# Later q/k passes on GpSimd, a router and second LayerNorm that start one head later, and small VectorE steps with one operand in PSUM

## The chip, the core and the metric

One core of a Trainium2 chip runs the whole kernel. The number that counts is the device time of one launch in microseconds (us); the kernel before takes 1414.42 us, the median of three runs (1410.4 to 1419.2). Five engines work in parallel, each through its own queue in order: TensorE (PE), VectorE (DVE), ScalarE (ACT), GpSimd (POOL) and SyncE (SP, here for DMAs alone). They meet only at semaphores.

## What is computed

One transformer block with adaptive LayerNorm over 8 batches of 512 tokens of width 128, 16 heads of 64:

```
h = layernorm(x) * (1 + ca) + sa
x = x + ga * attention(h)            # q, k normed per head; tanh soft clamp at 50; softmax; @ Wo
h = layernorm(x) * (1 + cb) + sb
x = x + gb * (shared_mlp(h) + routed(h))

# the router, per token: 16 experts in 4 groups
scores = sigmoid(h @ Wr);  sc = scores + e_bias
group score = sum of the two largest sc of a group; keep 2 groups, zero the others
tidx = top 4 of the masked sc (ties to the lower index)
weights = scores[tidx] / (their sum + 1e-20) * 2.5
```

## The kernel before, in words

The work is one software pipeline over 128 heads. A **slot** is `slot(b, h)`: for head h of batch b every engine runs its own list of steps, written out by hand, and the lists of all slots follow one another without a barrier. The batches -1, 0, 1, 6 and 7 are unrolled, 2 to 5 run in a loop with the same order. `s = 16 b + h` counts slots. In what follows "slot 13" is h = 13 of a batch.

What belongs to head h is spread over slots. Its q and k are projected in slot h-12 (PE), squared and scaled by gamma in slot h-11 (POOL), normed and split into two fp16 parts in slot h-7 (POOL), transposed in slot h-5 (PE) and copied into `QK` (ACT). The scores come in slot h-1 (PE), tanh (ACT), exp (ACT, the second half in slot h), then `ph` (fp16 of the probabilities, POOL) and `pl` (the rest, DVE) in slot h, and the product with V in slot h+1 (PE).

The order inside a slot, as far as it matters here:

- PE: eight transposes of `qks` into `M6` (L647; they wait for `qlo_rdy` of head h+5 and for `Vl` of the slot before), scores first half (L613, L614), a `down` matmul (L841), q/k projection (L590 to L592 into `M6`), `gate_up` of a feed-forward tile, scores second half, V projection, `spread` (L798), the 48 matmuls of `values(h-1)` (L628 to L630), in odd slots four transposes of a pair of heads, then `late`.
- ACT: tanh of the tile, the copy `QK<-M` (L499, waits for the transposes), exp of the second half of head h (L489), the copy `qk<-M` (L508), tanh, `Vh` (L530), tanh, exp of the first half of head h+1.
- POOL: `sq` (L427), `gam` (L431), `ph` (L438, waits for the exp), in slot 3 a split of `hQ` and in slot 5 one of `h2` (L446, L450), then the three q/k passes: the norm `qk<-qk,hn` (L457), the high part (L462) and the low part (L466), which signals `qlo_rdy`.
- DVE: the sums `ss` (L990), `Vl` (L1001), `hj` (L1015), `pl` (L1019), `rd` and `O_sb` (L1030, L1032), and in between, at the places p = 0 to 7 of `between`, the small steps: the reciprocal roots by Newton's method (`inverse_root`) for the q/k norms of four heads (slots 0, 4, 8, 12), for the next batch's first LayerNorm, for LN2 in slot 3, and the router (`route`).

Behind attention runs the feed-forward of the batch before, tile by tile: `FFN0 = 6` says that tile 0 is in slot 6 and tile 8 in slot 14. Ahead of it: the output projection into `ACC` in slots 0 to 2, LN2 in slot 3, its transposes `x2` (PE into `M7`, in slot 4 ahead of `values`), `h2T` and the router's exp (ACT, slot 4), the split of `h2` and the router (slots 5 and 6). PE waits for `x1_rdy` (L939) before `x2`.

Of the kernel before, what the change touches and what calls it, by code (L numbers as in the profile page):

```python
# [29 lines left out]
ALU = mybir.AluOpType  # L30
# [31 lines left out]
FFN0 = 6  # L62
VEC_STEPS = 147
# [3 lines left out]
def block_kernel(nc, x, wqkv, wo, wg, wu, wd, wr, gq, gk, nw, ebias, cT, wmod, out):  # L67
    ctx = ExitStack()
    with ctx:
# [43 lines left out]
        hn = sb("hn", [P, NW])  # L113
# [25 lines left out]
        ex = sb("ex", [P, NT, E])  # L139
        sco = sb("sco", [P, NT, E])  # L140
# [4 lines left out]
        gm = sb("gm", [P, NT, NG])  # L145
        top = sb("top", [P, NT, 8])
        sel = sb("sel", [P, NT, E])
        eq = sb("eq", [P, 3, NT, 2 * E])
        need = sb("need", [P, NT])
        cmb = sb("cmb", [P, NT, E])  # L150
# [23 lines left out]
        C16 = ACC[:, :].bitcast(F16)  # L174

# [13 lines left out]
        with nc.Block() as block:  # L189
# [13 lines left out]
            def _(pool):  # L203
# [25 lines left out]
            def _(dve):  # L229
# [7 lines left out]
                dve.wait_ge(built, 12)  # L237
# [149 lines left out]
        with nc.Block() as block:  # L387
# [25 lines left out]
            def _(pool):  # L413
                def slot(b, h):
# [32 lines left out]
                    if h == 5 and batch(b - 1):  # L447
# [3 lines left out]
                    if live(b, h, 7):  # L451

                        par, t, a = ((h + 7) // GH) % 2, (h + 7) % NT, s + 7
                        pool.wait_ge(hn_rdy, (GROUPS * b + (h + 7) // GH) + 1)
                        pool.wait_ge(kg_d, a + 1)
                        v = qk[:, par, t].rearrange("p r (h d) -> p (r h) d", d=DH)
                        nc.gpsimd.tensor_tensor(v, v, hn[:, t * 2 * GH:(t + 1) * 2 * GH].unsqueeze(2)  # L457
                                                .to_broadcast((P, 2 * GH, DH)), ALU.mult).then_inc(qn_d, 1)
# [7 lines left out]
                        nc.gpsimd.tensor_tensor(qks[:, (h + 7) % 2, :, 1, :],  # L466
                                                qk[:, par, t].rearrange("p r (h d) -> p (r h) d", d=DH),
                                                qks[:, (h + 7) % 2, :, 0, :], ALU.subtract).then_inc(qlo_rdy, 1)
# [3 lines left out]
            def _(act):  # L472
# [18 lines left out]
                def slot(b, h):  # L491
# [9 lines left out]
                    exponential(b, h, 1)  # L501
                    if live(b, h, 12):
# [15 lines left out]
                    if h == 5 and batch(c):  # L518
# [17 lines left out]
                    if h == 4 and batch(c):  # L536

                        act.wait_ge(x2_ps, b)
                        nc.scalar.activation(h2T[:], M7[:], ACT.Identity, scale=modC[:, 4:5],
                                             bias=modC[:, 3:4]).then_inc(h2_rdy, 1)  # L540
# [15 lines left out]
                    if batch(c) and h == 4:  # L556
                        act.wait_ge(lg_ps, b)
                        nc.scalar.activation(ex[:].rearrange("p t e -> p (t e)"), ACC[:, 0:NT * E], ACT.Exp,
# [26 lines left out]
            def _(pe):  # L585
# [47 lines left out]
                def slot(b, h):  # L633
# [27 lines left out]
                    if batch(c) and 2 <= tile <= NJ:  # L661
                        down(b, tile - 1)
                    if h == FFN0 + 1 and batch(c):

# [5 lines left out]
                    if h == 2 and batch(c):  # L670
                        output_projection(b, 6, PAIRS)
# [39 lines left out]
                    if h == 4 and batch(c):  # L711

                        pe.wait_ge(x1_rdy, NT * b)
                        if live(b, h, -4):
                            pe.wait_ge(ot_rdy, PAIRS * b + 1)
                        transpose4(M7, lambda t: xh[:, t, :]).then_inc(x2_ps, 1)
# [20 lines left out]
                def before_pair(b, h):  # L737

                    c = b - 1
                    if h == 1:  # L740
                        pe.wait_ge(ot_rdy, PAIRS * b - 1)
                        if batch(b - 2):
                            pe.wait_ge(out_rdy, b - 1)
# [5 lines left out]
                    elif batch(c) and h == FFN0 + 1:  # L749
                        pe.wait_ge(hj_rdy, (NJ - 1) * c + 1)  # L750
                    elif batch(c) and h < HEADS - 1:
                        pe.wait_ge(hj_rdy, (NJ - 1) * c + h - FFN0)
                    elif h == HEADS - 1 and batch(c):
                        pe.wait_ge(hj_rdy, (NJ - 1) * c + NJ - 1)
# [45 lines left out]
                def late(b, h):  # L800
                    c = b - 1
                    if h == 0 and batch(b - 2):

                        pe.wait_ge(yT_rdy, b - 1)
                        if live(b, h, -3):
                            pe.wait_ge(ot_rdy, PAIRS * b - 1)
                        transpose4(M7, lambda t: aT[:, t * P:(t + 1) * P]).then_inc(y_ps, 1)
                    if not batch(c):
                        return
                    if h == 0:  # L810
                        if first(c):
                            pe.wait_ge(ld_wo, 16)
                        output_projection(b, 0, 3)
                    if h == 1:
                        output_projection(b, 3, 6)
# [4 lines left out]
                    if h == 4:  # L820

                        if first(c):
                            pe.wait_ge(ld_wr, 16)
                        pe.wait_ge(h2_rdy, b)
                        for t in range(NT):
                            last = mm(ACC[:, t * E:(t + 1) * E], h2T[:, t * P:(t + 1) * P], wr_sb[:],
                                      start=True, stop=True)
                        last.then_inc(lg_ps, 1)
# [489 lines left out]
```

## Time and profile before

| what | value |
| --- | --- |
| median of three runs | 1414.42 us |
| span of the profiled execution | 1408.9 us |
| granted TensorE clock, mean | 0.910 |
| busy: DVE / PE / POOL / ACT | 1156.9 / 1053.4 / 990.1 / 859.5 us |
| `pl` of head 0 of batch 0, of head 15 of batch 7 | starts at 86.0 / 1347.8 us |
| `pl` of the first head of batches 1 to 7 | 223.1, 386.3, 551.0, 714.7, 881.5, 1045.8, 1216.2 us |
| DVE, the 15 router steps with two inputs in SBUF (L1214 to L1260, L1277) | 81.9 us in all, x8 each |
| DVE, the other LN2 steps on 4 columns: L916, L918, L924, L936 | 0.54, 0.65, 0.36, 0.70 us in the mean |

No engine is busy all the time, so the page must be read by waits and by single slots. `pl` of each head is one instruction on DVE; from one to the next in batch 3 it takes 8.3, 10.1, 9.7, 14.4, 11.1, 12.0, 8.3, 12.5, 8.5, 8.8, 7.8, 13.7, 9.0, 8.5, 7.7 and 13.2 us for h = 0 to 15. A row of the trace gives start, length, engine, line, operation and operands, and in brackets how long the engine sat idle just before and who released it. An instruction that is held by something inside the engine is not idle but long: its own length grows.

### The profile page before, as it was taken

What the parts mean: (1) busy time and instruction counts of PE and PEld (TensorE: products, weight loads), DVE (VectorE), ACT (ScalarE), POOL (GpSimd) and SP (SyncE); (2) the same over time, 40 slices, a digit from 0 to 9 for tenths busy, and PEclk for the clock granted to TensorE, in tenths of its full rate; (3) what the DMA queues carried; (4) which work ended last, traced back from release to release, by engine and by line L of the source; (5) the groups of instructions that cost most, each with busy time, mean ns of one, the idle gap of its engine ahead of it and who ended that gap; (6) DMA issues with size and microseconds to landing.
All of it is one profiled execution on the core that took longest, in us unless ns stands there. A gap on an engine that the chain in (4) does not pass through costs nothing. (4 is left out here: it accounts for less than half of the span.)

```text
span 1408.9 us, 29317 instructions
## 1 busy us (share of the span) xinstructions
PE 1053.4 (75%) x10662; PEld 745.3 (53%) x10662; DVE 1156.9 (82%) x2125; ACT 859.5 (61%) x1172; POOL 990.1 (70%) x773
## 2 busy tenths in 40 slices
PE   3567778578786887778786778868877688777867
PEld 2444455466555664556554565546645466455544
DVE  5877789998789878998879987998879888688656
ACT  1477886556765766667656667657655576566621
POOL 2687888758986778778777688867778667775210
PEclk9989999889998999999998999989988899889988
DMA  4010001000010001000010000100010000000000
GB/s 166 5 34 16 16 17 31 16 1 17 16 39 16 17 12 30 16 16 17 17 40 16 2 16 19 39 16 17 3 30 16 16 16 17 19 13 16 16 16 7
DMA packets 19675, 30.43 MB, mean 22 GB/s; under 512 B 2112, under 2 KB 14400, under 8 KB 19392
## 3 DMA queue, kind: packets, MB, share of 16 engines
q1 hardware_dynamic: 19520, 28.40, 7.3%
q8 instruction: 92, 1.51, 0.5%
q14 instruction: 63, 0.52, 0.1%
HBM read 9.52 MB, written 2.10 MB: 8 GB/s over the span
## 5 line engine op out<-in xcount | busy, mean ns | idle before, releaser
L438 POOL TENSOR_SCALAR ph<-pr 128x2048 f16<-128x2048 f32 x128 | 248.2, 1939 | 260.1 <-ACT pr L489 259.8
L1019 DVE TENSOR_TENSOR pl<-pr,ph 128x2048 f16<-128x2048 f32 x128 | 316.7, 2474 | 4.2 <-POOL ph L438 4.2
L489 ACT ACTIVATE pr<-pr 128x1024 f32<-128x1024 f32 x256 | 270.4, 1057 | 0.0
L480 ACT ACTIVATE pr<-S 128x1024 f32<-128x1024 f32 x256 | 261.3, 1024 | 4.5 <-DVE pl L1019 4.5
L628 PE MATMUL O<-Vh,ph 128*128 128x65 f16 x2048 | 224.0, 203 | 3.3 <-DVE O_sb L1032 3.3
L629 PE MATMUL O<-Vl,ph 128*128 128x64 f16 x2048 | 223.0, 201 | 0.0
L630 PE MATMUL O<-Vh,pl 128*128 128x65 f16 x2048 | 222.7, 202 | 0.0
L466 POOL TENSOR_TENSOR qks<-qk,qks 128x512 f16<-128x512 f32 x128 | 210.2, 1642 | 10.7
L613 PE MATMUL S<-QK 128*128 128x512 f16 x512 | 206.9, 404 | 1.7 <-DMA KS<-QK 1.7
L614 PE MATMUL S<-QK,KS 128*128 128x512 f16 x512 | 204.3, 399 | 0.0
L628 PEld LDWEIGHTS O<-Vh,ph 128*128 128x128 f16 x2048 | 199.9, 103 | 7.8 <-DVE pl L1019 4.3
L629 PEld LDWEIGHTS O<-Vl,ph 128*128 128x128 f16 x2048 | 201.3, 104 | 4.8 <-issue 1.4
L499 ACT ACTIVATE QK<-M 128x1024 f16<-128x1024 f16 x128 | 130.9, 1023 | 118.1 <-PE M L647 115.7
L630 PEld LDWEIGHTS O<-Vh,pl 128*128 128x128 f16 x2048 | 200.7, 103 | 0.0
L457 POOL TENSOR_TENSOR qk<-qk,hn 128x512 f32<-128x512 f32 x128 | 140.1, 1095 | 13.8 <-DVE hn L1115 13.3
L462 POOL TENSOR_SCALAR qks<-qk 128x512 f16<-128x512 f32 x128 | 130.3, 1018 | 25.3 <-POOL qk L457 19.4
L427 POOL TENSOR_TENSOR sq<-qk 128x512 f32<-128x512 f32 x101 | 135.9, 1345 | 9.8 <-DVE ss L990 9.8
L572 ACT ACTIVATE xh<-M 128x256 f32<-128x256 f32 x126 | 48.4, 384 | 150.8 <-PE M L592 145.5
L647 PE MATMUL M<-ident,qks 128*128 128x128 f16 x1024 | 83.8, 228 | 65.8 <-DVE Vl L1001 52.4
L990 DVE TENSOR_REDUCE ss<-sq 128x8 f32<-128x512 f32 x128 | 87.0, 680 | 55.0 <-POOL sq L427 52.4
L431 POOL TENSOR_TENSOR qk<-qk,gam 128x256 f32<-128x256 f32 x128 | 110.3, 862 | 22.5 <-ACT sq L513 7.4
L647 PEld LDWEIGHTS M<-ident,qks 128*128 128x128 f16 x1024 | 67.5, 103 | 85.9 <-issue 56.4
(202 smaller groups left out, 2475.4 us busy)
## 6 DMA issues: line engine op xcount, KB each, us to landing
KS<-QK SPq DMA_DIRECT2D x64, 256.0 KB, 3.6
x_in<-in_x SPq DMA_DIRECT2D x8, 256.0 KB, 2.9
x<-in_x SPq DMA_DIRECT2D x8, 256.0 KB, 3.5
out<-hb SPq DMA_DIRECT2D x8, 256.0 KB, 2.6
pr<-in_wqkv SPq DMA_DIRECT2D x1, 1536.0 KB, 7.0
OT<-in_wg SPq DMA_DIRECT2D x1, 576.0 KB, 10.9
OT<-in_wu SPq DMA_DIRECT2D x1, 576.0 KB, 11.8
wd_sb<-in_wd SPq DMA_DIRECT2D x1, 576.0 KB, 12.8
```

Of the source, the lines that this page charges most:

```text
L438: nc.gpsimd.tensor_scalar(ph[:, h % 2].rearrange("p a q -> p (a q)"), pr[:, h % 2].rearrange("p a q -> p (a q)"), 1.0, 0.0, ALU.mult, ALU. ...
L457: nc.gpsimd.tensor_tensor(v, v, hn[:, t * 2 * GH:(t + 1) * 2 * GH].unsqueeze(2) .to_broadcast((P, 2 * GH, DH)), ALU.mult).then_inc(qn_d, 1)
L466: nc.gpsimd.tensor_tensor(qks[:, (h + 7) % 2, :, 1, :], qk[:, par, t].rearrange("p r (h d) -> p (r h) d", d=DH), qks[:, (h + 7) % 2, :, 0, ...
L480: nc.scalar.activation(pr[:, k, 2 * u:2 * u + 2, :], S[u][:], ACT.Tanh, scale=QSCALE * QSCALE / SOFTCLAMP).then_inc(tanh_d, 1)
L489: nc.scalar.activation(half, half, ACT.Exp, scale=SOFTCLAMP * DH ** -0.5).then_inc(exp_d, 1)
L613: mm(S[u][:, a, :], QK[:, 1, r, ks], QK[:, 0, r, :], start=True, stop=False)
L614: last = mm(S[u][:, a, :], KS[:, r, ks], QK[:, 0, r, :], start=False, stop=True)
L628: mm(o, ph[:, k % 2, t, qs], Vh[:, t, k, :], start=(t == 0), stop=False)
L629: mm(o[:, 0:DH], ph[:, k % 2, t, qs], Vl[:, t, k, :], start=False, stop=False)
L630: last = mm(o, pl[:, k % 2, t, qs], Vh[:, t, k, :], start=False, stop=(t == NT - 1))
L647: last = nc.tensor.transpose(T16[:, n, :], qks[:, (h + 5) % 2, n].rearrange("p a d -> p (a d)"), ident16[:])
L1019: V.tensor_tensor(pl[:, h % 2], pr[:, h % 2], ph[:, h % 2], ALU.subtract).then_inc(plo_rdy, 1)
```

## The change

1. GpSimd's three q/k passes work on head h+6 in slot h, not h+7. PE still transposes head h+5 in slot h. `hn` gets two buffers.
2. `FFN0` is 7: tile 0 in slot 7, tile 8 in slot 15, its last `down` in slot 0 of the next batch. The output's transposes and sum move to slot 1, the output projection to slots 1 and 2 (four pairs each).
3. `x2` moves behind `values` in slot 4 (into `late`), `h2T`, the router's matmul and exp to slot 5, the router's steps and the splits of `h2` to slots 6 and 7.
4. The steps of LN2 and of the router keep one operand in the PSUM bank `ACC`. The running count of ties is one `tensor_tensor_scan` over 64 columns with a 0/1 mask `seg` in place of four shifted adds. In all, DVE has 146 counted steps a batch, not 147.

```diff
-FFN0 = 6
+FFN0 = 7
...
-                    if live(b, h, 7):
+                    if live(b, h, 6):
...
-                        if live(b, h, 5):
-                            hold(pool, t_ps, s + 5 + 1)
-                        nc.gpsimd.tensor_scalar(qks[:, (h + 7) % 2, :, 0, :],
+                        if live(b, h, 4):
+                            hold(pool, t_ps, s + 4 + 1)
+                        nc.gpsimd.tensor_scalar(qks[:, (h + 6) % 2, :, 0, :],
...
-                    X, Y, T = nx[:, cols], ny[:, cols], nt_[:, cols]
+                    X, Y, T = (n2x, ny[:, cols], n2t) if cols == LN2 else (nx[:, cols], ny[:, cols], nt_[:, cols])
...
-                            done(v.scalar_tensor_tensor(T, Y, -0.5, Y, ALU.mult, ALU.mult))
+                            done(v.scalar_tensor_tensor(T, X, -0.5, Y, ALU.mult, ALU.mult))
...
-                        done(V.tensor_tensor(sel[:], scb[:], fourth, ALU.is_gt))
-                        done(V.tensor_tensor(tie[:, :, now], scb[:], fourth, ALU.is_equal))
+                        done(V.tensor_tensor(sel[:], scb_p, fourth, ALU.is_gt))
+                        done(V.tensor_tensor(tie_p, scb_p, fourth, ALU.is_equal))
...
+                        done(V.tensor_tensor_scan(run_p.rearrange("p t e -> p (t e)"),
+                                                  seg[:].rearrange("p t e -> p (t e)"),
+                                                  tie_p.rearrange("p t e -> p (t e)"), 0.0, ALU.mult, ALU.add))
```

On POOL, at the start of the pipeline, before: `gam` for five heads, then the three passes of head 0 (L457, L462, L466).

```order
L446 TENSOR_TENSOR hQ1<-aux,hj 128x512 [waits hQ_up]
L431 TENSOR_TENSOR qk<-qk,gam 128x256 [waits sqa_d,gam_rdy,qk_ev]
L431 TENSOR_TENSOR qk<-qk,gam 128x256 [waits sqa_d,qk_ev] x4
L457 TENSOR_TENSOR qk<-qk,hn 128x512 [waits kg_d,hn_rdy]
L462 TENSOR_SCALAR qks<-qk 128x8x64 [waits qn_d]
L466 TENSOR_TENSOR qks<-qk,qks 128x8x64 [waits qhi_d]
```

The same place now.

```order
L456 TENSOR_TENSOR hQ1<-aux,hj 128x512 [waits hQ_up]
L441 TENSOR_TENSOR qk<-qk,gam 128x256 [waits sqa_d,gam_rdy,qk_ev]
L441 TENSOR_TENSOR qk<-qk,gam 128x256 [waits sqa_d,qk_ev] x5
L467 TENSOR_TENSOR qk<-qk,hn 128x512 [waits kg_d,hn_rdy]
L472 TENSOR_SCALAR qks<-qk 128x8x64 [waits qn_d]
L476 TENSOR_TENSOR qks<-qk,qks 128x8x64 [waits qhi_d]
```

One `gam` more stands ahead of the first passes: from here on each slot's passes serve a head that is one nearer to its transposes. The pattern of a slot is otherwise the same.

On PE in slot 4, before: the V projection ends, then the transposes of `xh` for LN2, then `values`.

```order
L590 MATMUL M6<-wqkv_sb0,hV0 128x256
L591 MATMUL M6<-wqkv_sb1,hV0 128x256
L592 MATMUL M6<-wqkv_sb0,hV1 128x256
L599 MATMUL M7<-ident,xh 128x128 x4
L628 MATMUL O<-Vh,ph 128x65
```

Now they stand between the last matmul of `values` in slot 4 and the transposes of slot 5.

```order
L638 MATMUL O<-Vh,ph 128x65
L639 MATMUL O<-Vl,ph 128x64
L640 MATMUL O<-Vh,pl 128x65
L609 MATMUL M7<-ident,xh 128x128 x4
L657 MATMUL M6<-ident16,qks 128x128 x8
L623 MATMUL S0<-QK 128x512
```

The 48 matmuls of `values` no longer stand behind LN2; the next slot's q/k transposes do.

On DVE, the middle of the router between two `pl`, before (slots 5 and 6).

```order
L1245 TENSOR_TENSOR sel<-scb,top 128x64
L1246 TENSOR_TENSOR eq<-scb,top 128x4x16
L1030 RECIPROCAL rd<-O 128x4
L1032 TENSOR_TENSOR O_sb<-O,rd 128x4x64
L1250 TENSOR_REDUCE need<-sel 128x4
L1251 TENSOR_TENSOR eq<-eq 128x4x16
L1252 TENSOR_TENSOR eq<-eq 128x4x16
```

The same steps now (slots 6 and 7).

```order
L1252 TENSOR_TENSOR sel<-ACC,top 128x64
L1253 TENSOR_TENSOR ACC<-ACC,top 128x64
L1053 SCALAR_TENSOR_TENSOR xh<-xh,M7 128x256
L1059 SCALAR_TENSOR_TENSOR hj<-xh,M7 128x256
L996 TENSOR_REDUCE ss<-sq 128x8
L1256 TENSOR_REDUCE need<-sel 128x4
L1257 SCALAR_TENSOR_TENSOR ACC<-seg,ACC 128x64
L1261 TENSOR_TENSOR runs<-ACC,need 128x64
```

`O_sb` now comes ahead of `sel`, the comparisons read PSUM and SBUF, and the scan (printed as L1257) stands for the shifted adds.

## Rows read from the trace of the kernel before

**Rows 1.** Waits: waiting, line, waited for, us in total, times, longest.

```profile
PE M L599 <- DVE xh L939: 52.7, 9, 8.2
...
POOL qk L457 <- DVE hn L1115: 13.3, 10, 4.3
...
PE M L647 <- POOL qks L466: 3.4, 3, 1.7
```

**Rows 2.** Timeline of PE, batch 3: the q/k transposes of single slots.

```profile
647.00 0.61 PE L647 MATMUL M<-ident,qks 128*128 128x128 f16 x8
...
655.82 0.62 PE L647 MATMUL M<-ident,qks 128*128 128x128 f16 x8
...
678.75 0.62 PE L647 MATMUL M<-ident,qks 128*128 128x128 f16 x8
...
686.02 0.61 PE L647 MATMUL M<-ident,qks 128*128 128x128 f16 x8
```

**Rows 3.** Timeline of ACT, slot 13 of batch 3.

```profile
679.41 1.02 ACT L499 ACTIVATE QK<-M 128x1024 f16<-128x1024 f16 x1
680.33 1.05 ACT L489 ACTIVATE pr<-pr 128x1024 f32<-128x1024 f32 x1
```

**Rows 4.** Timeline of POOL, slots 13 and 14 of batch 3.

```profile
681.67 1.90 POOL L438 TENSOR_SCALAR ph<-pr 128x2048 f16<-128x2048 f32 x1 [5.98 <-ACT pr L489]
683.53 1.04 POOL L457 TENSOR_TENSOR qk<-qk,hn 128x512 f32<-128x512 f32 x1
684.87 0.62 POOL L462 TENSOR_SCALAR qks<-qk 128x512 f16<-128x512 f32 x1 [0.29 <-POOL qk L457]
685.57 3.08 POOL L466 TENSOR_TENSOR qks<-qk,qks 128x512 f16<-128x512 f32 x1
688.61 1.04 POOL L427 TENSOR_TENSOR sq<-qk 128x512 f32<-128x512 f32 x1
689.73 0.74 POOL L431 TENSOR_TENSOR qk<-qk,gam 128x256 f32<-128x256 f32 x1
```

**Rows 5.** Timeline of DVE, slot 13 of batch 3.

```profile
685.28 2.34 DVE L1019 TENSOR_TENSOR pl<-pr,ph 128x2048 f16<-128x2048 f32 x1
```

**Rows 6.** Timeline of POOL: the third q/k pass of slots 15, 3, 7, 10, 11, 15.

```profile
541.13 1.16 POOL L466 TENSOR_TENSOR qks<-qk,qks 128x512 f16<-128x512 f32 x1
...
579.30 3.14 POOL L466 TENSOR_TENSOR qks<-qk,qks 128x512 f16<-128x512 f32 x1
...
624.04 1.16 POOL L466 TENSOR_TENSOR qks<-qk,qks 128x512 f16<-128x512 f32 x1
...
655.38 3.08 POOL L466 TENSOR_TENSOR qks<-qk,qks 128x512 f16<-128x512 f32 x1
...
665.84 1.16 POOL L466 TENSOR_TENSOR qks<-qk,qks 128x512 f16<-128x512 f32 x1
...
704.80 1.16 POOL L466 TENSOR_TENSOR qks<-qk,qks 128x512 f16<-128x512 f32 x1
```

**Rows 7.** Groups by line and shape, DVE: busy us, mean ns, then idle before.

```profile
L1030 DVE RECIPROCAL rd<-O 128x4 f32<-128x4 f32 x128 | 22.0, 172 | 1.2 <-PE O L630 1.2
L922 DVE TENSOR_TENSOR nt_<-nt_,nx 128x4 f32<-128x4 f32 x30 | 17.7, 591 | 1.0
L920 DVE SCALAR_TENSOR_TENSOR nt_<-ny 128x4 f32<-128x4 f32 x30 | 17.4, 579 | 0.8
L1246 DVE TENSOR_TENSOR eq<-scb,top 128x64 f32<-128x64 f32 x8 | 11.2, 1403 | 0.0
...
L1272 DVE RECIPROCAL need<-need 128x4 f32<-128x4 f32 x8 | 1.4, 172 | 0.0
```

**Rows 8.** Timeline of PE, batch 0: the transposes of slots 11 and 12.

```profile
171.58 0.61 PE L647 MATMUL M<-ident,qks 128*128 128x128 f16 x8
178.21 0.61 PE L647 MATMUL M<-ident,qks 128*128 128x128 f16 x8
```

**Rows 9.** The third q/k pass of slot 11 on POOL, same stretch.

```profile
181.51 1.16 POOL L466 TENSOR_TENSOR qks<-qk,qks 128x512 f16<-128x512 f32 x1
```

More of the change, by code:

```diff
@@ L501, in slot @@
                     exponential(b, h, 1)
+                    if h == 5 and batch(c):
+                        act.wait_ge(x2_ps, b)
+                        nc.scalar.activation(h2T[:], M7[:], ACT.Identity, scale=modC[:, 4:5],
+                                             bias=modC[:, 3:4]).then_inc(h2_rdy, 1)
                     if live(b, h, 12):
@@ L517, in slot @@
                         nc.scalar.activation(hQ[0][:], upQ, ACT.Copy).then_inc(hQ_hi, 1)
-                    if h == 5 and batch(c):
+                    if h == FFN0 - 1 and batch(c):
                         act.wait_ge(h2_up, b)
@@ L662, in slot @@
                         down(b, tile - 1)
+                    if h == 0 and batch(b - 2) and not (isinstance(b, int) and b > NB):
+                        down(b - 1, NJ - 1)
+                    if h == 1 and batch(b - 2):
+                        pe.wait_ge(yT_rdy, b - 1)
+                        transpose4(ACC, lambda t: aT[:, t * P:(t + 1) * P]).then_inc(y_ps, 1)
                     if h == FFN0 + 1 and batch(c):
@@ L710, in slot @@
                             part(wqkv_sb, g, slice(2 * GW, 3 * GW))).then_inc(v_ps, 1)
[L711 to L716, printed above, removed]
+                    if h == 5 and batch(c):
+                        if first(c):
+                            pe.wait_ge(ld_wr, 16)
+                        pe.wait_ge(h2_rdy, b)
+                        for t in range(NT):
+                            last = mm(ACC[:, t * E:(t + 1) * E], h2T[:, t * P:(t + 1) * P], wr_sb[:],
+                                      start=True, stop=True)
+                        last.then_inc(lg_ps, 1)
                     if ffn and tile == 0:
@@ L820, in late @@
                     if h == 4:
[L822 to L828, printed above, removed]
+                        pe.wait_ge(x1_rdy, NT * b)
+                        if live(b, h, -4):
+                            pe.wait_ge(ot_rdy, PAIRS * b + 1)
+                        transpose4(M7, lambda t: xh[:, t, :]).then_inc(x2_ps, 1)
                     if h == FFN0 + 1:
@@ L1231, in route @@
-                        done(settled().tensor_tensor(b4[:, :, :, 1], b4[:, :, :, 1],
+                        done(V.tensor_tensor(e4, other, own, ALU.is_equal))
+                        done(settled().tensor_tensor(b4[:, :, :, 1], e4,
                                                      lt[:].unsqueeze(1).to_broadcast((P, NT, NG, NG)), ALU.mult))
-                    if step == 4:
+                    if step == 5:
                         done(settled().tensor_reduce(gm[:].rearrange("p t g -> p (t g)"),
```

166 lines of the change are left out of this document (77 added, 89 removed).

## The prediction

> **What bounds the kernel now.** I read the engine table first: DVE is busy for 1157 of 1409 us, PE for 1053, POOL for 990, so none alone sets the end. Then the starts of `pl`: a batch takes about 164.5 us, with long slots (12 to 14 us) after h = 3, 7, 11 and 15 and short ones (7.7 to 8.8 us) among the rest. The long ones hold the Newton steps of four heads' norms on DVE; the ones after h = 3 to 5 hold LN2 and the router. Then the groups by shape [rows 7]: a DVE step on 4 columns takes 172 ns when nothing holds it (L1030), but the two LN2 forms with two inputs in SBUF take 591 and 579 ns in the mean, and the tie comparison L1246 1403 ns. They are not idle, they are held, and the timeline shows a POOL pass beside each. The other direction is as strong: the third q/k pass on POOL takes 1.16 us, and 3.08 us when `pl` runs [rows 4 to 6]. So DVE and POOL share something that only one of them can use at a time. Last the waits: PE stands 52.7 us for `x1` in slot 4, 6.6 us a batch [rows 1].
>
> **The light slot in detail.** Slot 13 of batch 3, counted from T, the start of its q/k transposes at 678.75 [rows 2]. ACT copies `QK` at T + 0.66 and takes the exp at T + 1.58 [rows 3]. POOL makes `ph` at T + 2.92, the passes at + 4.78, + 6.12 and + 6.82, and ends the third at 688.65, T + 9.90 [rows 4], because `pl` came at T + 6.53 and held it [rows 5]. The next transposes start at 686.02, T + 7.27 [rows 2], 2.63 us **before** that third pass ends. Today they may: they use a head whose passes ended a slot earlier. In slot 10 it is T = 647.00, third pass ended at 658.46, next T at 655.82 [rows 2, 6]: 11.46 against 8.82. In batch 0 the transposes of slot 12 start at 178.21, the passes of slot 11 end at 182.67 [rows 8, 9].
>
> **The change, part by part.**
>
> *Passes one head later.* PE in slot h then needs what POOL makes in slot h-1. That closes a ring which was open: transposes, `QK` copy, exp, `ph`, three passes, next transposes. Its length is the pitch of a light slot, and POOL can no longer lag behind and catch up in a long slot. From the rows above: 0.66 + 0.92 + 1.34 to the start of `ph`, 1.86 to the first pass, 1.34 and 0.70 to the third, 1.16 for it, 0.05 to PE: 8.0 us if `pl` never comes between. But `pl` needs 2.3 us of the shared resource in every slot. POOL's own six steps are 1.90 + 1.04 + 0.62 + 1.16 + 1.04 + 0.74 = 6.5 us [rows 4, 6], and of the ring only about 1.1 us (from the end of `gam` to the exp) is free for it. So if `pl` comes behind the third pass it pushes `sq`, and `ph` moves from T + 2.9 to T + 4.15: 9.3 us. If it comes between passes: 8.0 + 2.2 = 10.2. In even feed-forward slots `ph` stands at T + 4.4 in slot 10, since ACT's first tanh waits for a `gate_up` that PE runs behind the transposes, and the passes end at T + 11.46. If the two cases alternate in such a pair it is 8.05 + 11.5, 9.8 us each; if `pl` always comes between, 10.2 and 11.5, 10.85 each. I take 10.0 as the mean over all 12 light slots of a batch: nearer the slots of [rows 2, 4], where `pl` comes between, than 9.3. Bounds 9.3 and 10.85.
>
> A group of four slots, from the third pass of slot 4k + 3 to the next such one, takes 40.15, 42.76, 41.80 and 38.96 us in batch 3 (ends at 542.29, 582.44, 625.20, 667.00, 705.96) [rows 6]. The last splits into 11.75 for the long slot (667.00 to T of slot 13) and 27.2 for three light ones. With the ring it is 11.75 + 3 x 10.0 = 41.75. The long slot is DVE's Newton chain, which starts from the `sq` behind that third pass, and it stays. So slots 12 to 15: +2.8. Slots 8 to 11: 0, plus 1.0 because the router's last steps and the `cT` copy now stand in front of and in slot 8's Newton steps: +1.0. Slots 0 to 3: 41.75 + 1.3 (the `hQ` split lies between `ph` and the passes, inside the ring) - 40.15: +2.9. What the later `hn` copy could save is small: POOL waits 13.3 us for it in the whole run [rows 1].
>
> *LN2 and router steps in PSUM, the scan.* Two LN2 forms lose 0.42 and 0.41 us each, three times a batch: 2.5 us. The other four LN2 lines lose 0.37, 0.48, 3 x 0.19 and 0.53 over the same 0.17 (the table of the profile), 1.9 us: 4.4. In the router L1246 alone loses 1.2; the fifteen steps with two SBUF inputs take 81.9 / 8 = 10.2 us a batch, and unheld, at 0.22 (a guess between 0.17 for 4 columns and 0.62 for L462's 512), 3.3: they lose 7. So at most 11.5 us of DVE a batch (4.4 + 7). The scan replaces four adds of about 0.22 us unheld; no row shows a scan, its bounds are 0.17 us (a 4-column step, L1030) and 2.34 us (`pl`, 2048 columns [rows 5]); 64 columns are near the first, so 0.2 to 0.4 us: part of the same gain. A PSUM operand I cost at nothing: L1030 reads PSUM and takes 172 ns, L1272 does the same operation on 4 columns in SBUF in 172 ns [rows 7]. The Trainium skill (VectorE: DVE Perf Modes, section The TRN2 errata) gives a PSUM source 120 fixed cycles where an SBUF source has 58; by that rule about 30 steps would each cost 65 ns more, an estimate of 2 us a batch and 16 us in all. The trace does not agree: the two rows are equal.
>
> *`x2` behind `values`, attention to feed-forward one head wider.* PE's 6.6 us stall in slot 4 goes; behind `x2` now stand slot 5's transposes, but LN2 ends earlier. The router leaves slots 5 and 6 for 6 and 7; slot 4 and 5 become light, and in 6 and 7 `pl` is late (DVE is full), so it falls behind the third pass (9.3). What of the 11.5 us reaches the end is limited by the ring: 42.76 can only fall to about 41.75 + 1.3 (the `h2` split) - 4.5 = 38.5, **-4.2** a batch. Feed-forward tile 8 in slot 15 adds some 2.4 us of DVE and 2 of PE to a slot that now waits for POOL anyway: nothing, and 2 us a batch if that cover is gone. The output's transposes in slot 1 likewise.
>
> **Sum.** Per batch 2.8 + 1.0 + 2.9 - 4.2 = +2.5 us, times 7 (batches 1 to 7): +17. Batch 0 takes 137.1 us (`pl` at 86.0 and 223.1), four groups of 34.3; it has no `sq` on POOL, but `pl` comes with the end of `ph`, so the ring is 10.0 there too: 4 x 10.0 - 34.3 = +5.7 a group, +23. Against this profile's own 1408.9: 1449. The median of the runs shown is 5.5 above that span: **1454 us**. With 9.3 the same sum gives -6.0 a batch, +12 for batch 0, in all -30: 1384. With 10.85 (and 10.2 in batch 0): +12.7 a batch, +26: 1529. So half a microsecond of the ring is worth some 45 us.
>
> **The rivals.**
>
> *A, faster: the ring does not bind, the freed steps do.* Behind the long slots the transposes come well after the passes they will need (673.9 would be enough for the 678.75 of [rows 2]: 667.00 + 6.9, the length of six POOL steps and their gaps). If PE's wait is taken up by slack that I miss, light slots keep 8.4 us, and what is gained is LN2's 4.5 and most of the router in slots 3 to 7, some 9 us a batch: 1414 - 72 = 1342; with a ring at 9.3, 1384. It decides if the mean light slot stays under 9.6 us. [...]
>
> *B, no change.* Ring at 9.6 to 9.8: the loss of the light slots and the gain of slots 3 to 7 cancel: 1405 to 1435. `pl` comes behind the third pass in half of the slots.
>
> *C, more than I say.* `pl` between passes in every slot and a full slot 15: 1530.
>
> **How the numbers follow.** My forecast (ring at 9.8 to 10.4) and C together 0.62, B 0.15, A 0.23. The range 8 times in 10: 1370 (half of A is left out) to 1510 (most of C is). A measurement of this kernel can't tell less than about 1% (14 us) from no change. Faster by over 1% 0.24, within 1% 0.14, slower 0.62.
>
> **What the profile after would show.** PE's transposes of `qks` waiting for POOL's third pass: 3.4 us now [rows 1], over 100 us then, spread over most light slots, and the distance from transposes to transposes there 9.3 to 10.5 us. LN2's and the router's steps near 0.2 us. No wait of PE for `xh` of LN2. Batch 0 longer by about 20 us. I am wrong if that wait stays below 30 us, if `pl` keeps falling behind the third pass, or if the long slots shrink too.

## The result and the profile after

The kernel after takes **1480.1 us** (median of four runs, 1478.5 to 1484.2), the kernel before 1412.4 beside it (1409.8 to 1419.2): 4.8% slower, ratio 1.0483 with a 95% interval of 1.0444 to 1.0522. The span of its profiled execution is 1478.9 us against 1408.9, at a mean granted TensorE clock of 0.887 against 0.910.

Busy time on the page of after: us, share of the span, instructions.

```profile
PE 1095.8 (74%) x10662; PEld 764.3 (52%) x10662; DVE 1077.2 (73%) x2117; ACT 858.6 (58%) x1172; POOL 1013.3 (69%) x774
```

DVE is busy for 80 us **less** than before and the kernel is 70 us longer. Shares of busy time say nothing here. The waits of after do (waiting, line, waited for, us in total, times, longest). The new lines are: q/k transposes L657, `QK` L509, exp L499, `ph` L448, passes L467, L472 and L476, `pl` L1025, `cT` copy L1207.

```profile
POOL ph L448 <- ACT pr L499: 319.3, 111, 9.1
ACT QK L509 <- PE M L657: 197.1, 73, 6.8
PE M L657 <- POOL qks L476: 187.1, 70, 5.5
...
PE M L813 <- DVE cT_sb L1207: 23.9, 7, 4.3
...
PE M L609 <- DVE xh L945: 13.9, 2, 8.2
```

The three top rows are one ring seen from three places: PE waits for POOL's third pass, ACT for PE's transposes, POOL for ACT's exp. The wait of PE was 3.4 us in [rows 1]. ACT and POOL waited in these places before, too (POOL 259.8 us for the exp); what is new is that PE waits for the third pass. The wait for LN2, 52.7 us in nine places in [rows 1], is left at two, the start of the program and its tail. The fourth row was 3.4 us in six places before and comes back below.

The third pass itself is no longer than it was. This is its group before; in after its mean is 1616 ns.

```profile
L466 POOL TENSOR_TENSOR qks<-qk,qks 128x512 f16<-128x512 f32 x128 | 210.2, 1642 | 10.7
```

It was held as much before, when PE did not wait for it.

DVE by line and shape in after: busy us, mean ns, idle before.

```profile
L928 DVE TENSOR_TENSOR nt_<-nt_,ny 128x36 f32<-128x36 f32 x42 | 27.8, 663 | 1.4
...
L1036 DVE RECIPROCAL rd<-O 128x4 f32<-128x4 f32 x128 | 22.0, 172 | 1.2 <-PE O L640 1.2
...
L928 DVE TENSOR_TENSOR ACC<-ACC,ny 128x4 f32<-128x4 f32 x24 | 4.1, 170 | 0.8
L926 DVE SCALAR_TENSOR_TENSOR ACC<-ACC,ny 128x4 f32<-128x4 f32 x24 | 4.0, 166 | 0.6
...
L1257 DVE TENSOR_TENSOR_SCAN ACC<-seg,ACC 128x64 f32<-128x64 f32 x8 | 2.3, 285 | 0.0
...
L1253 DVE TENSOR_TENSOR ACC<-ACC,top 128x64 f32<-128x64 f32 x8 | 1.8, 222 | 0.0
...
L1272 DVE RECIPROCAL wsum<-ACC 128x4 f32<-128x4 f32 x8 | 1.4, 172 | 0.0
```

Beside [rows 7]: the LN2 forms fall from 591 and 579 ns to 170 and 166, the tie comparison from 1403 to 222, and a reciprocal that reads PSUM takes 172 ns like one that reads SBUF. The scan takes 285 ns. The Newton steps of the norms still have two operands in SBUF and are still held (663 ns).

Steps with one input were held as well: of the LN2 lines in the table of the profile, L936 took 702 ns, L918 647 and L916 540. In after the same step with its output in PSUM takes 166 ns (`ACC<-mv`, L942) and beside it the one that stays in SBUF 485 (`nx<-mv`).

**Where the 70 us are.** From the `pl` of head 0 to the next batch's, in us (batch 7: to its last `pl`). Batches 2 to 5 run in the loop. The experiments in the lower rows are told below.

| batch | 0 | 1 | 2 | 3 | 4 | 5 | 6 | 7 |
| --- | --- | --- | --- | --- | --- | --- | --- | --- |
| before | 137.1 | 163.2 | 164.7 | 163.6 | 166.9 | 164.3 | 170.3 | 131.6 |
| after | 151.2 | 162.3 | 179.2 | 180.8 | 178.4 | 180.0 | 166.4 | 134.0 |
| after, `pl` kept behind (`e3_pl_behind`) | 144.4 | 162.1 | 171.0 | 170.7 | 170.9 | 167.1 | 166.8 | 128.4 |
| after, no loop (`e4_after_unrolled`) | 152.0 | 163.3 | 167.2 | 167.3 | 167.2 | 167.3 | 167.7 | 133.9 |
| before, no loop (`e5_before_unrolled`) | 137.4 | 164.3 | 170.2 | 170.7 | 170.7 | 170.6 | 173.1 | 131.1 |
| passes back (`e1_passes_back`) | 137.2 | 158.9 | 162.8 | 163.8 | 163.8 | 163.2 | 159.5 | 124.9 |

The loss sits in batch 0 (+14.1) and in the loop (59 us in four batches). Batches 1 and 6, with the same order on every engine but written out, are 1 and 4 us **shorter** than before (part of this is that batch 6 of before, at 170.3, is slower than its loop). A look at slot 13, a light one, shows what differs in after. In the loop (batch 3), timelines of PE, POOL and DVE:

```profile
714.68 0.62 PE L657 MATMUL M<-ident,qks 128*128 128x128 f16 x8
724.62 1.03 PE L657 MATMUL M<-ident,qks 128*128 128x128 f16 x8 [2.53 <-POOL qks L476]
```

```profile
717.60 1.90 POOL L448 TENSOR_SCALAR ph<-pr 128x2048 f16<-128x2048 f32 x1 [4.73 <-ACT pr L499]
719.46 1.04 POOL L467 TENSOR_TENSOR qk<-qk,hn 128x512 f32<-128x512 f32 x1
720.80 0.62 POOL L472 TENSOR_SCALAR qks<-qk 128x512 f16<-128x512 f32 x1 [0.29 <-POOL qk L467]
721.50 3.07 POOL L476 TENSOR_TENSOR qks<-qk,qks 128x512 f16<-128x512 f32 x1
```

```profile
721.18 2.37 DVE L1025 TENSOR_TENSOR pl<-pr,ph 128x2048 f16<-128x2048 f32 x1
```

`pl` starts at T + 6.50 and the third pass 0.32 us behind it, at T + 6.82. The pass takes 3.07 us instead of 1.16 and ends 1.02 us behind `pl`. PE, which now needs it, starts at T + 9.94. The same slot in batch 6, written out, where T is 1247.16:

```profile
1251.74 1.04 POOL L467 TENSOR_TENSOR qk<-qk,hn 128x512 f32<-128x512 f32 x1
1252.87 0.62 POOL L472 TENSOR_SCALAR qks<-qk 128x512 f16<-128x512 f32 x1
1253.57 1.16 POOL L476 TENSOR_TENSOR qks<-qk,qks 128x512 f16<-128x512 f32 x1
1254.68 3.09 POOL L437 TENSOR_TENSOR sq<-qk 128x512 f32<-128x512 f32 x1
```

Here the exp releases `ph` 0.2 us sooner (T + 2.71) and the second pass follows the first after 0.09 us instead of 0.29. The third pass starts at T + 6.41, 0.1 us ahead of `pl` (T + 6.51), takes 1.16 us, and PE starts at T + 7.62. What is held now is `pl` (3.20 us) and `sq`, for which no step of the ring waits. **Some 0.4 us in the start of one instruction decide over 2.3 us of a slot.** Slots 10 and 14 of the loop show the same: 10.0 us where the third pass starts 0.1 us or more ahead of `pl`, 12.0 to 12.2 where it starts level with it or behind.

A held pass has a second effect, on TensorE's clock. In the fence above PE's next transposes take 1.03 us instead of 0.62. PE had stood idle for 2.53 us, and from 724.6 to 727.6 the granted clock is 0.50, the lower of its two levels (1.2 GHz against 2.4), after 1.00 up to 721.4. In this slot `ph` starts at T + 5.00; in slot 14 of the same order written out, where the transposes take 0.62 us, at T + 4.23. Of the 64 groups of transposes in batches 2 to 5, 26 take over 0.9 us in after, 4 in before and 8 in after written out. What the clock costs by itself is in no run.

### The profile page after: what moved, and what is told of

Its sections match the earlier page's. It is cut to its first block and busy times, and to the rows that moved or that the text cites. A ratio compares the mean times of both kernels' runs of the same rounds, so it can differ in the third digit from the quotient of the medians.

```text
span 1478.9 us, 29302 instructions
## 1 busy us (share of the span) xinstructions
PE 1095.8 (74%) x10662; PEld 764.3 (52%) x10662; DVE 1077.2 (73%) x2117; ACT 858.6 (58%) x1172; POOL 1013.3 (69%) x774
## 5 line engine op out<-in xcount | busy, mean ns | idle before, releaser
L448 POOL TENSOR_SCALAR ph<-pr 128x2048 f16<-128x2048 f32 x128 | 243.3, 1901 | 319.5 <-ACT pr L499 319.3
L1025 DVE TENSOR_TENSOR pl<-pr,ph 128x2048 f16<-128x2048 f32 x128 | 322.7, 2521 | 0.0
L499 ACT ACTIVATE pr<-pr 128x1024 f32<-128x1024 f32 x256 | 270.3, 1056 | 0.0
L657 PE MATMUL M<-ident,qks 128*128 128x128 f16 x1024 | 96.3, 249 | 214.0 <-POOL qks L476 187.1
L509 ACT ACTIVATE QK<-M 128x1024 f16<-128x1024 f16 x128 | 130.8, 1022 | 198.5 <-PE M L657 197.1
L623 PE MATMUL S<-QK 128*128 128x512 f16 x512 | 225.4, 440 | 1.2 <-DMA KS<-QK 1.2
L624 PE MATMUL S<-QK,KS 128*128 128x512 f16 x512 | 221.2, 432 | 0.0
L638 PE MATMUL O<-Vh,ph 128*128 128x65 f16 x2048 | 214.3, 200 | 1.8 <-DVE O_sb L1038 1.8
L476 POOL TENSOR_TENSOR qks<-qk,qks 128x512 f16<-128x512 f32 x128 | 206.8, 1616 | 10.7
L639 PE MATMUL O<-Vl,ph 128*128 128x64 f16 x2048 | 213.7, 198 | 0.0
L640 PE MATMUL O<-Vh,pl 128*128 128x65 f16 x2048 | 213.6, 199 | 0.0
L657 PEld LDWEIGHTS M<-ident,qks 128*128 128x128 f16 x1024 | 72.5, 111 | 236.4 <-POOL qks L476 175.8
L1007 DVE SCALAR_TENSOR_TENSOR Vl<-M,rV,Vh 128x256 f16<-128x256 f32 x120 | 57.5, 479 | 154.4 <-ACT Vh L545 154.0
L441 POOL TENSOR_TENSOR qk<-qk,gam 128x256 f32<-128x256 f32 x128 | 140.0, 1094 | 30.4 <-ACT sq L528 15.3
L1053 DVE SCALAR_TENSOR_TENSOR xh<-xh,M 128x256 f32<-128x256 f32 x126 | 52.3, 415 | 134.9 <-ACT xh L582 134.2
L437 POOL TENSOR_TENSOR sq<-qk 128x512 f32<-128x512 f32 x101 | 147.9, 1465 | 0.8 <-DVE ss L996 0.8
L467 POOL TENSOR_TENSOR qk<-qk,hn 128x512 f32<-128x512 f32 x128 | 145.4, 1136 | 0.4 <-DVE hn L1121 0.4
## 6 DMA issues: line engine op xcount, KB each, us to landing
OT<-in_wg SPq DMA_DIRECT2D x1, 576.0 KB, 10.5
OT<-in_wu SPq DMA_DIRECT2D x1, 576.0 KB, 11.5
```

The source lines that it names most:

```text
L437: nc.gpsimd.tensor_tensor(sq[:], qk[:, par, t].rearrange("p r n -> p (r n)"), qk[:, par, t].rearrange("p r n -> p (r n)"), ALU.mult).then_ ...
L448: nc.gpsimd.tensor_scalar(ph[:, h % 2].rearrange("p a q -> p (a q)"), pr[:, h % 2].rearrange("p a q -> p (a q)"), 1.0, 0.0, ALU.mult, ALU. ...
L476: nc.gpsimd.tensor_tensor(qks[:, (h + 6) % 2, :, 1, :], qk[:, par, t].rearrange("p r (h d) -> p (r h) d", d=DH), qks[:, (h + 6) % 2, :, 0, ...
L499: nc.scalar.activation(half, half, ACT.Exp, scale=SOFTCLAMP * DH ** -0.5).then_inc(exp_d, 1)
L623: mm(S[u][:, a, :], QK[:, 1, r, ks], QK[:, 0, r, :], start=True, stop=False)
L624: last = mm(S[u][:, a, :], KS[:, r, ks], QK[:, 0, r, :], start=False, stop=True)
```

## The experiments

All were timed beside the kernel before on the same chip; its median was 1412 to 1418 us in the four groups of runs, so ratios are given.

**The passes put back on head h+7, all else as after.**

```diff
-                    if live(b, h, 6):
+                    if live(b, h, 7):
...
-                        if live(b, h, 4):
-                            hold(pool, t_ps, s + 4 + 1)
+                        if live(b, h, 5):
+                            hold(pool, t_ps, s + 5 + 1)
```

> The changed kernel with only GpSimd's three q/k passes put back on head h+7 (hn keeps its two buffers); nothing is left out. Ring theory: PE's wait for the third pass (187 us in the changed kernel) falls under 10 us, the ring is open again and only the freed VectorE steps are left: 1340 to 1385 us, 1365 most likely. Rival 'wider spread': tile 8 in slot 15 and the router in slots 6 and 7 are what costs: 1450 to 1480 us. Rival 'PSUM operands are dear': also above 1450 us.

1382.3 us, ratio 0.9772 (0.9738 to 0.9807): 98 us faster than after, 2.3% faster than before. The passes are the whole loss, and more; the time is in the range of the ring theory, and both rivals are out. PE's idle time ahead of its transposes goes from 214 to 84 us, and its main releaser is no longer POOL:

```profile
L657 PE MATMUL M<-ident,qks 128*128 128x128 f16 x1024 | 90.6, 240 | 84.2 <-DVE Vl L1007 70.2
```

PE's wait for the third pass is 3.1 us, as it was in before. Batch 0 is back at 137.2 us. The wait for LN2 is back in part:

```profile
PE M L609 <- DVE xh L945: 27.0, 9, 8.2
```

So its absence in after is not the work of `x2` behind `values` alone: with that order and the ring open, seven waits of 1.0 to 3.3 us are left between start and tail.

**The passes alone, on before.** The POOL block of after (and `hn` in two buffers), the rest as before.

```diff
-                    if live(b, h, 7):
+                    if live(b, h, 6):
...
-        hn = sb("hn", [P, NW])
+        hn = sb("hn", [P, 2, NW])
```

> The kernel before with only the passes on head h+6 (with the second buffer of hn that this needs); nothing is left out. Ring theory: batch 0 longer by 14 us, the loop's batches by 15 us and more, since nothing is gained in slots 3 to 7: 1480 to 1530 us, 1500 most likely, PE's wait for the third pass over 150 us. Rival 'wider spread' or 'PSUM operands are dear': within 1% of 1412 us.

1478.4 us, ratio 1.0472 (1.0447 to 1.0497): +65, 2 us below the range that was expected (1480 to 1530). The ring appears with this edit alone.

```profile
PE M L647 <- POOL qks L466: 180.1, 60, 6.1
```

**The steps in PSUM and the scan alone, on before.**

```diff
-                            done(v.scalar_tensor_tensor(T, Y, -0.5, Y, ALU.mult, ALU.mult))
+                            done(v.scalar_tensor_tensor(T, X, -0.5, Y, ALU.mult, ALU.mult))
...
-                        done(V.tensor_tensor(tie[:, :, now], scb[:], fourth, ALU.is_equal))
+                        done(V.tensor_tensor(tie_p, scb_p, fourth, ALU.is_equal))
```

> The kernel before with only the LN2 and router steps in PSUM and the scan; same places, passes on h+7; nothing is left out. Theory (held steps are on the path of slots 3 to 6): LN2's 4.4 and most of the router's 7 us a batch come off: 1335 to 1385 us, 1360 most likely. Rival 'the held time only moves': what VectorE no longer waits, pl or GpSimd's passes wait in its place: 1395 to 1420 us. Rival 'PSUM operands are dear' (65 ns each): 1425 us or more.

1364.9 us, ratio 0.9655 (0.9626 to 0.9685): 49 us faster than before. This part of the change is all gain, and no run shows a cost of a PSUM operand.

**The spread alone** (`FFN0 = 7`, `x2` behind `values`), with all steps in SBUF and the passes on h+7.

```diff
-FFN0 = 6
+FFN0 = 7
...
-                        output_projection(b, 6, PAIRS)
+                        output_projection(b, 4, PAIRS)
```

> The changed kernel with the passes back on h+7 and with the router, LN2 and tie count as before (all in SBUF): only the spread over one head more, x2 behind values, and the second buffer of hn are left; nothing is left out. Theory (PE's 6.6 us stall in slot 4 is beside VectorE's work and gives little): 1385 to 1410 us, 1398 most likely. Rival 'wider spread costs': 1430 us or more. Rival 'the stall was on the path': 6.6 us a batch come off, 1360 us.

1440.5 us, ratio 1.0190 (1.0168 to 1.0213): +27 where about -16 was expected: a miss, and the rival that the wider spread costs (1430 or more) was right. With the steps in PSUM (1364.9 against 1382.3 with passes back) the spread costs 17 (9 with both written out, below). One new wait is that for `cT`. Before, slot 7 of batch 3: the transposes of `cs`, the copy, PE's next user.

```profile
619.84 0.49 PE L667 MATMUL ACC<-ident,cs 128*32 128x128 f16 x4 [0.29 <-DVE cs L1277]
...
623.92 0.38 PE L798 MATMUL M<-cT_sb,expand 128*128 128x512 f16 x1 [0.57 <-DVE cT_sb L1201]
```

After, slot 8, PE and then DVE:

```profile
656.27 0.40 PE L683 MATMUL ACC<-ident,cs 128*32 128x128 f16 x4 [0.58 <-DVE cs L1277]
...
664.05 0.59 PE L813 MATMUL M<-cT_sb,expand 128*128 128x512 f16 x1 [3.88 <-DVE cT_sb L1207]
```

```profile
658.56 0.77 DVE L1109 TENSOR_TENSOR nx<-ss,clamp 128x32 f32<-128x32 f32 x1
659.36 0.97 DVE L922 TENSOR_SCALAR nt_<-nx 128x32 int32<-128x32 int32 x1
...
661.55 1.03 DVE L926 SCALAR_TENSOR_TENSOR nt_<-nx,ny 128x32 f32<-128x32 f32 x1
...
663.28 0.29 DVE L928 TENSOR_TENSOR nt_<-nt_,ny 128x32 f32<-128x32 f32 x1
663.50 0.40 DVE L1207 COPY cT_sb<-ACC 32x512 f16<-32x512 f16 x1
```

The copy is the same 0.4 us, but in slot 8 it stands in DVE's order behind eight steps of the norms (658.56 to 663.57), the longest of them held, and starts 7.2 us after its transposes. Before it stood behind none and started at 623.37, 3.5 us after them. PE waits 3.88 us for it; the wait is 23.9 us in seven batches of after and 31.4 with the passes back.

That this wait is the spread's cost is not shown. From transposes to transposes, summed over batches 2 to 5, passes back is 11.1 us longer than the PSUM steps alone. Slot 8 is 24.0 us longer, but slots 6, 7 and 9 are 25.2 shorter, since the router's work moved; slots 15, 0, 1 and 2 together are 13.8 longer. There the spread puts feed-forward tile 8, its last `down` and the output's transposes. Counted from `pl` to `pl`, slots 6 to 9 are 8.1 us longer and slots 15 to 2 6.2, so the rows do not settle the place.

**Only the output projection a slot later**, on before with PSUM steps.

```diff
-                    if h == 0:
+                    if h == 1:
...
-                        output_projection(b, 0, 3)
-                    if h == 1:
-                        output_projection(b, 3, 6)
+                        output_projection(b, 0, 4)
```

> The kernel before with the PSUM operands and the scan (1365 us) and one piece of the spread: the output projection's pairs 0 to 3 at the end of slot 1 and the others in slot 2, instead of 0 to 2, 3 to 5 and the others in slots 0, 1 and 2. If the spread's 17 us lie in its first slots (pl to pl in slot 1 is 2.3 us longer with it, six batches), this run is at 1375 to 1382 us. Rival, they lie where the FFN starts a slot later (slots 7, 8 and 14, together 5.3 us longer): 1362 to 1368 us.

1363.4 us, ratio 0.9646 (0.9599 to 0.9693): no cost, as the rival said. So the 17 us are not in the later output projection by itself. The other parts of the spread (the output's transposes in slot 1, feed-forward and router a slot later, `x2` behind `values`) were not run one by one, nor was a kernel with the `cT` copy ahead of the norms' steps. Which of them costs the 17 us stays open.

**`pl` made to wait for the third pass**, all else as after.

```diff
                         dve.wait_ge(phi_d, s + 1)
+                        if live(b, h, 6):
+                            dve.wait_ge(qlo_rdy, s + 6 + 1)
```

> The kernel after with one wait more: pl on DVE also waits for the third q/k pass (of head h+6) of its slot, so that it can never run ahead of or between the passes on POOL. Ring theory of the prediction (a ring that pl does not enter takes 8.0 us, one in which it pushes sq 9.3, one in which it enters between the passes 10.2): slots of 9.9 in loop batches fall to 8.0 to 9.3, the PE wait for the third pass falls, and the kernel gets 30 to 60 us faster than after, 1420 to 1450 us. Rival, the ring is set by POOL's sum of work and pl only trades places: the values Vl and the exp that follow pl come 1.5 us later in each slot and the time is within 1% of after, 1465 to 1495 us. Second rival, pl is itself on the path (it feeds the values, which feed the pair's transposes): slower than after, 1500 us or more.

1429.8 us, ratio 1.0102 (1.0044 to 1.0159): **a wait added to an engine makes the kernel 50 us faster** than after, in the middle of the expected range. PE's wait for the third pass falls from 187.1 to 71.8 us. Groups of this kernel: `pl` and the third pass, busy us and mean ns.

```profile
L476 POOL TENSOR_TENSOR qks<-qk,qks 128x512 f16<-128x512 f32 x128 | 151.2, 1181 | 10.7
L1027 DVE TENSOR_TENSOR pl<-pr,ph 128x2048 f16<-128x2048 f32 x128 | 343.5, 2684 | 105.3 <-POOL qks L476 105.0
```

In after these were:

```profile
L1025 DVE TENSOR_TENSOR pl<-pr,ph 128x2048 f16<-128x2048 f32 x128 | 322.7, 2521 | 0.0
L476 POOL TENSOR_TENSOR qks<-qk,qks 128x512 f16<-128x512 f32 x128 | 206.8, 1616 | 10.7
```

DVE stands idle for 105 us more and `pl` is 21 us longer, but the third pass saves 55.6 us, and that one is on the ring. Slot 13 of batch 3 (T = 695.18):

```profile
702.00 1.16 POOL L476 TENSOR_TENSOR qks<-qk,qks 128x512 f16<-128x512 f32 x1
```

```profile
703.21 0.62 PE L657 MATMUL M<-ident,qks 128*128 128x128 f16 x8 [0.61 <-POOL qks L476]
```

The slot is 8.03 us long: the 8.0 of the prediction's sum of steps. Slots 10 and 14 take 9.3.

**The same wait where the ring is open**, on before with PSUM steps and passes on h+7.

```diff
+                        if live(b, h, 7):
+                            dve.wait_ge(qlo_rdy, s + 7 + 1)
```

> The kernel before with the PSUM operands and the scan (1365 us), and pl waiting for the third pass of its slot (head h+7 there). Control for the same wait in the kernel after, which saved 50 us: if it saved them because the next transposes wait for the third pass, then here, where they wait for a pass a slot older, the wait brings nothing and holds pl in the slots in which the third pass ends late (before it ended 11.2 to 11.5 us behind the transposes in slots 10 and 11, pl began at 6.7 to 7.7): slower, 1375 to 1410 us. Rival, two long accesses that lie side by side cost both engines time wherever they are: faster than 1365, about 1345 us.

1403.8 us, ratio 0.9931 (0.9901 to 0.9961): 39 us **slower** than the same kernel without it (1364.9). Its third pass is as short as above, and that brings nothing: PE waits for it 12.3 us in the whole run, against 187.1 in after. What is left is `pl`, which now waits 116.3 us.

```profile
L476 POOL TENSOR_TENSOR qks<-qk,qks 128x512 f16<-128x512 f32 x128 | 150.4, 1175 | 10.7
```

So making the pass short pays on the ring and not off it.

**After, before, PSUM steps alone, and passes back, each with batches 2 to 5 written out.**

```diff
-            with eng.Fori(2, NB - 2) as b:
+            for b in range(-1, NB):
```

> The kernel after with batches 2 to 5 written out instead of run as a loop; the order on each engine is the same. In after the batches written out (1 and 6) are 1 to 4 us shorter than before's, those of the loop 11 to 17 us longer; in the written ones the second pass begins about 0.1 us after the first, in the loop about 0.3 us after it, and the third pass then misses pl's start (T + 6.50) by about 0.3 us. Race theory: batches 2 to 5 become 162 to 168 us, together about 50 to 60 us shorter, 1415 to 1435 us, and slot 13 takes 7.6 instead of 9.9 us from transposes to transposes. Rival, batches 1 and 6 are short because of their place in the program (less left over from the batch before): batches 2 to 5 stay at 176 to 181 and the time at 1465 to 1490 us.

> Control for the run above: the kernel before, with batches 2 to 5 written out. With passes on head h+7 the third pass has a slot of slack, so a pass that begins 0.2 us sooner should be worth little: 1395 to 1415 us by the race theory (its batches 1 and 6 are 163 and 170 us beside 164 to 167 in the loop). Rival, waits on register values cost every engine alike: then it falls by as much as after does, to about 1355 us.

> The kernel before with the PSUM operands and the scan alone (1365 us with the loop) and with batches 2 to 5 written out. Its batches 1 and 6 took 155.2 and 160.1 us, those of the loop 160.4 to 160.7, so by the race theory unrolling is worth 0 to 20 us: 1345 to 1365 us. Rival, every wait on a register's value counts: 1310 to 1325 us.

> The kernel after with the passes back on head h+7 (1382 us with the loop) and batches 2 to 5 written out; beside the kernel after written out (1437.7 us) it gives the price of the passes where the third pass wins its start. Theory of two parts: in the loop the passes cost 98 us, of which 42 to 50 are third passes of 3.07 us behind pl and the rest is the ring itself, 8.0 us and more at its shortest; then this run is at 1375 to 1395 us and the passes cost 43 to 63 us without the loop. Rival, the loop costs this order as much as it costs the kernel after: then it falls by 42 too, to about 1340 us, and the passes cost 98 us in either form.

After: 1437.7 us, ratio 1.0169 (1.0102 to 1.0237), 42 faster than with the loop (1415 to 1435 was expected, a miss by 3 us; the batches and slot 13 came as expected); the profiled batches 2 to 5 are all at 167.2 or 167.3 us and slot 13 takes 7.63 us. Before: 1434.3, 1.0131 (1.0072 to 1.0190), 18 slower, a miss: neither theory had it; its batches 2 to 5 settle at 170.2 to 170.7 like its batch 6. PSUM steps: 1364.5, 0.9641 (0.9586 to 0.9696), no change. Passes back: 1373.5, 0.9713 (0.9668 to 0.9759), 9 faster. The race for the start in after written out, slot 13 of batch 3:

```profile
704.25 1.16 POOL L466 TENSOR_TENSOR qks<-qk,qks 128x512 f16<-128x512 f32 x1
705.37 3.09 POOL L427 TENSOR_TENSOR sq<-qk 128x512 f32<-128x512 f32 x1
```

```profile
704.35 3.21 DVE L1015 TENSOR_TENSOR pl<-pr,ph 128x2048 f16<-128x2048 f32 x1
```

Part of the 42 us is not the race: at each of the loop's three returns PE's first transposes of after stand still for 3.2 to 3.7 us with no wait that the profile shows, some 10.5 us, and written out they don't. One such row of after:

```profile
751.15 1.03 PE L657 MATMUL M<-ident,qks 128*128 128x128 f16 x8 [3.73 <-issue]
```

That is about the 9 us of the kernel with passes back, so an estimate of 32 us is left for the race, with what the clock adds to it. The slots agree: from transposes to transposes, summed over batches 2 to 5, after is 48.2 us longer in the loop than written out. Slots 5, 9, 11 and 13 hold 33.6 of them (in the loop `pl` comes ahead of the third pass there in 15 of 16 cases, written out behind it), and slot 15, which ends with the return, 15.4. It is an estimate all the same: PE stands still at the returns of the PSUM kernel too (3.1 to 3.3 us), and written out that one gains nothing.

Nor is the race settled by the form of the code alone. Batch 0 is written out in both kernels; one of its third passes is held in after and five in after written out, and it takes 151.2 and 152.0 us.

The price of the passes is then 98 us in the loop (1480.1 - 1382.3) and 64 us without it (1437.7 - 1373.5). The upper end of the expected 43 to 63 is missed by one, and the time is 1.5 us below the expected 1375 to 1395. Measured in the other way, with the wait in the loop, it is 1429.8 - 1382.3 = 48.

**After with the SBUF steps of before.**

```diff
-                            done(v.scalar_tensor_tensor(T, X, -0.5, Y, ALU.mult, ALU.mult))
+                            done(v.scalar_tensor_tensor(T, Y, -0.5, Y, ALU.mult, ALU.mult))
```

> The kernel after with the LN2 and router steps of before (all operands in SBUF, ties by shifted sums). The prediction gave these steps 4.2 us a batch; done alone on before they gave 48.6 us. If slots 4 to 7 wait for LN2 in the ring as they did before, this is 30 to 50 us slower than after, 1510 to 1530 us; if the ring sets the time and hides them, 1478 to 1490 us.

1503.1 us, ratio 1.0646 (1.0583 to 1.0709): 23 us slower than after, between the two cases. Under the ring the PSUM steps are worth about half of the 49 us that they are worth alone.

## Why the prediction was right, and where its sizes were off

The direction, the mechanism and its sign in the profile were right: the passes a head later close a ring of PE, ACT and POOL, and PE waits 187 us (over 100 was said) for the third pass. The time, 26 us above the forecast, is inside the range, in part by luck: with light slots of 9.4 us the prediction's own sum gives 1394 (its 1384 for 9.3, and 10), and the kernel with such slots, after written out, takes 1437.7. The terms other than the light slots were some 40 us too small. By its own steps:

- **The ring's length.** The sum of its steps, 8.0 us without `pl`, was measured at 8.03 where `pl` is kept away. The mean of light slots was taken as 10.0. It is two numbers: 10.4 in the loop (mean over batches 2 to 5, all slots but 1, 4, 8 and 12), 9.4 in the same slots written out, and 9.3 with the added wait. The same slots of before have a mean of 9.6, because its slots 0 and 6 are long; so this mean alone doesn't give the loss. The prediction read one batch of the loop and used it for all. In the loop a light slot is mostly 9.94 (slots 9, 13) and 10.0 or 12.1 (10, 14); written out 7.63 and 11.12, the alternating pair (8.05 + 11.5) that the prediction wrote down and did not take.
- **The four groups of slots**, by third pass of slot 4k + 3 as in the prediction, for batch 3: slots 0 to 3 47.7 us against 40.15 (+7.6; +2.9 was said), 4 to 7 39.9 against 42.76 (-2.9; -4.2), 8 to 11 48.9 against 41.80 (+7.1; +1.0), 12 to 15 42.6 against 38.96 (+3.7; +2.8). In batch 6, written out: +6.5, -8.8, -2.3, +1.4, in all -3.1.
- **The step that failed most** is "the long slot ... stays". Mean of batches 2 to 5, from the end of the third pass of slot 4k + 3 to the transposes of slot 4k + 5: before slot 9 it goes from 13.2 to 16.8 us and before slot 13 from 11.8 to 14.0. In slots 12 to 15 one reason can be read: in before the transposes of slot 12 start 3.7 us ahead of the end of slot 11's third pass (663.32 against 667.00), so the 11.75 held a head start, which the ring takes away. In batch 3 of after the transposes of slot 12 start at 702.08, behind the pass at 702.03, and those of slot 13 12.65 us after that end. In slots 8 to 11 the cause is open. The sum put 1.0 us there for the router's last steps and the `cT` copy, and no wait of PE for the copy; but that wait (3.4 us a batch) does not explain it. With the passes back it is longer (4.5 us a batch) and the group takes 41.3 us; with the passes alone, on before, it is at most 0.6 us in a slot and the group takes 49.1. Before it is 41.9 and in after 47.6.
- **Slots 0 to 3** lost the cover that was named ("2 us a batch if that cover is gone"): in the same batches 40.8 us before, 44.6 with the passes back, 41.3 with the PSUM steps alone, 47.8 in after. About half of the loss is there with the ring open.
- **Batch 0:** +14.1 instead of +23. Its third passes are not held in the second half (only the second passes of slots 10 and 14 are, 2.63 us), and those slots take 7.7 to 9.6 us, so 10.0 was too long there. Passes back removes all of it (137.2).
- **PSUM steps:** taken at 4.2 us a batch. Alone on before they are worth 48.6 us, in the mean 6.9 in seven batches; on after, 23.0, or 3.3. An operand in PSUM costs next to nothing (172 and 172 ns; the 4-column step of L928 in after 170 with it and 162 all in SBUF), as said, and the estimate of 2 us a batch by the Trainium skill's fixed cycles (VectorE: DVE Perf Modes, section The TRN2 errata) is not what these rows show. The scan, put at 0.2 to 0.4 us, took 0.285.
- **`x2` and the spread:** LN2's stall was to go, and in the seven batches between start and tail it did (seven waits of 5.0 to 7.5 us before; the 6.6 a batch of the prediction had start and tail in them). With the ring open a third of it is still there (27.0 us, of which start and tail are 13.9), so the ring hides part of the stall. That the spread costs 17 to 27 us by itself was not foreseen; it was put at 1.0 us a batch, or 3.0 without the cover.
- **Rivals.** A (faster) asked for light slots under 9.6 and a PE wait taken up by slack; the slots were 9.4 without the race and the time still 1430 to 1438, so its sum was wrong too; slot 8, 18.0 us with the added wait and 11.5 before, is in none of its terms. B (no change) is what the change would be without the loop: 1437.7 against 1434.3 for before, both written out. C's ring has `pl` ahead of one of the passes in every slot; in batch 3 of after it is so in 9 of 16 slots, in batch 6 in 4.

## What to carry to other kernels

An edit that shortens the distance between a producer and its consumer to one stage can turn slack into a ring, as here. Add the ring's steps up, and add to them everything that can hold one of its instructions; then ask what in the other slots had a head start that the ring takes away. When two engines exclude each other, look at which instruction of the ring starts within half a microsecond of a long one on the other engine: that start time is a parameter, and a wait that fixes the order may pay although it idles an engine. Price each part of a bundle alone: here the steps in PSUM give 1364.9 us (1363.4 with the later projection), 3.5% better than before and 7.8% better than the bundle.

## What the runs showed of the hardware

In slot 13, who starts first settles which of two conflicting instructions is held: 0.1 us ahead, the third pass takes 1.16 us and `pl` 3.21; 0.3 us behind, 3.07 and 2.37. POOL's next step is then held instead (`sq` 3.09 us). The Trainium skill says the same (SBUF — State Buffer, section Who interferes with whom: issue order decides who blocks, for the whole instruction), and these rows agree. A step with one input can be held too: the `hn` copy (L1121, 32 columns) takes 0.18 us as a rule, and 1.84 in slot 13 of batch 6 of after, where it starts at 1249.97, 0.1 us behind `ph` on POOL (1249.87 to 1251.77).

From the first pass to the second, which depends on it, POOL takes 0.29 us in the loop and 0.09 in code written out (medians), and at each return of the loop PE stands idle for 3.2 to 3.7 us in after. Neither predicts the total: written out, the four orders change by +18, 0, -9 and -42 us. Why before loses 18 stays open.
